# First loads and ones of the 1024-token heads in the stage before; transposes, reciprocals and a buffer clear later in their order

## The edit

A new class `HeadsFirst` holds the tiles of q, k and v of the 1024-token heads, so that they exist already in the stage that makes the inputs. There GpSimd fills the rows of ones, and SyncE issues the load of batch 0 (24 loads of q and k parts, two of v, and the bias rows for the edge heads) at the third round, ahead of that round's stores. In `many_heads_attention` the transposes of the maxima move behind the second half of the second pass and the mixing, `LAG` grows by one step for these heads, and the reciprocals of the sums come two steps later relative to it. In the first attention, GpSimd arms the first piece of the clear before its loop over batches and the second piece behind the gather of edge rows.

```diff
...
             if search:
                 search.prepare(pool)
             pool.tensor_copy(xs[:], m.xnT[:, 0, :]).then_inc(S["staged"], 1)
+            if routed:
+                aim_spare(pool, zeros, zeroed, cleared, 0)
             for b in range(1, B):
-                if routed:
-                    pool.wait_ge(S["staged"], b)
-                    aim_spare(pool, zeros, zeroed, cleared, b - 1)
-                    pool.wait_ge(zeroed, b + 1)
                 pool.wait_ge(S["v_made"], b)
                 pool.tensor_copy(xs[:], m.xnT[:, b, :]).then_inc(S["staged"], 1)
             if search:
                 search.gather(pool)
+            if routed:
+                for k in range(1, ROUTED_TILES // STEP_TILES):
+                    aim_spare(pool, zeros, zeroed, cleared, k)
 
         @block.tensor
         def _(pe):
...
         return dram.rearrange("l c b n -> l c (b n)") if self.together else dram[b]
 
 
+class HeadsFirst:
+
+
+    def __init__(self, m, ctx, name, scratch, bias_parts=None):
+        self.scratch, self.bias_parts = scratch, bias_parts
+        self.qs, self.ks = (m.sb(f"{name}_{x}", [P, 8 * N], BF16, ctx) for x in ("qs", "ks"))
+        self.vs = m.sb(f"{name}_vs", [P, 1, N // P, 8 * SLOT], F32, ctx)
+        self.cleared, self.biased = (m.nc.alloc_semaphore(f"{name}_{x}") for x in ("cleared", "biased"))
+        self.qk_loaded, self.v_loaded = ([m.nc.alloc_semaphore(f"{name}_{x}_loaded{s}") for s in range(2)] for x in ("qk", "v"))
+
+    def clear(self, pool):
+        last = STACK + (6 if self.bias_parts is not None else 3)
+        for rows in (self.qs, self.ks):
+            pool.memset(rows[STACK:last, :].bitcast(F32), TWO_ONES).then_inc(self.cleared, 1)
+
+    def load_qk(self, sp, b, s, loaded):
+        for parts, dram, slots in ((self.qs, self.scratch.q, Q_PART), (self.ks, self.scratch.k, K_PART)):
+            for slot, level in enumerate(slots):
+                rows = slice(slot * HD, (slot + 1) * HD)
+                to, src = parts[rows, 4 * s * N:4 * (s + 1) * N], dram[b, level].rearrange("(g r) n -> r g n", r=HD)[:, 4 * s:4 * (s + 1), :]
+                if parts is self.qs:
+                    to, src = to.rearrange("r (c j n) -> r c j n", c=2, j=4), src.rearrange("r j (c n) -> r c j n", c=2)
+                else:
+                    to = to.rearrange("r (j n) -> r j n", j=4)
+                sp.dma_start(to, src).then_inc(loaded, 16)
+
+    def load_v(self, sp, b, s):
+        cols = slice(s * 4 * SLOT, (s + 1) * 4 * SLOT)
+        sp.dma_start(self.vs[:, 0, :, cols], self.scratch.v[b, :, :, cols]).then_inc(self.v_loaded[s], 16)
+
+    def load(self, sp):
+        for s in range(2):
+            self.load_qk(sp, 0, s, self.qk_loaded[s])
+            if s == 0:
+                sp.wait_ge(self.cleared, 2)
+                if self.bias_parts is not None:
+                    sp.dma_start(self.ks[STACK:STACK + 3, :], self.bias_parts.rearrange("l h n -> l (h n)")).then_inc(self.biased, 16)
+            self.load_v(sp, 0, s)
+
+
 class HeadsEarly:
 
 
...
     G = R if whole else 1
     HP = min(4, 512 // CH) if whole else 1
     GR = 4 // HP
-    LAG = T + (6 if whole else 2)
+    LAG = T + (6 if whole else 3)
     NUSES = CPB * (UC // G + 1)
     LOADS = 2 * len(Q_PART) * 16
     assert NUSES % 2 == 0 and SLOTS % 2 == 0
...
         if early is not None:
             qs, ks, vs, cleared, qk_loaded, v_loaded = early.qs, early.ks, early.vs, early.cleared, early.qk_loaded, early.v_loaded
         else:
-            qs, ks = (sb(x, [P, 8 * NBUF * n], BF16) for x in ("qs", "ks"))
-            vs = sb("vs", [TN, 1, T, 8 * SLOT])
-            cleared = m.sem(f"{name}_cleared", ctx)
-            qk_loaded = [m.sem(f"{name}_qk_loaded{s}", ctx) for s in range(2)]
-            v_loaded = [m.sem(f"{name}_v_loaded{i}", ctx) for i in range(2)]
+            qs, ks, vs, cleared, qk_loaded, v_loaded = first.qs, first.ks, first.vs, first.cleared, first.qk_loaded, first.v_loaded
         prob = [sb(f"prob{i}", [TN, HP * CH]) for i in range(2 * GR)]
         mx, mrest, mparts = sb("mx", [TN, UC]), sb("mrest", [TN, UC]), sb("mparts", [TN, 3, UC], BF16)
         mrows = [sb(f"mrows{c}", [UC, 3, TN], BF16) for c in range(NROW)]
...
                     for c in range(CPB):
                         rows(b, c)
             else:
-                for s in range(2):
-                    load_qk(0, s, qk_loaded[s])
-                    if s == 0:
-                        sp.wait_ge(cleared, 2)
-                        if bias_parts is not None:
-                            sp.dma_start(ks[STACK:KB, :], bias_parts.rearrange("l h n -> l (h n)")).then_inc(biased, 16)
-                    load_v(0, s)
                 for g in range(2 * B):
                     b, s = g // 2, g % 2
                     rows(b, s * NH)
                     if 1 <= g < 2 * B - 1:
 
                         sp.wait_ge(scored, 4 * g * NH * T)
-                        load_qk((g + 1) // 2, (g + 1) % 2, qk_loaded[(g + 1) % 2])
+                        first.load_qk(sp, (g + 1) // 2, (g + 1) % 2, qk_loaded[(g + 1) % 2])
                     for h in range(1, NH):
                         rows(b, s * NH + h)
                     if 1 <= g < 2 * B - 1:
                         sp.wait_ge(kept, g * NH)
-                        load_v((g + 1) // 2, (g + 1) % 2)
+                        first.load_v(sp, (g + 1) // 2, (g + 1) % 2)
                     if 1 <= g <= len(later):
                         later[g - 1].load(sp)
             if ahead is not None:
...
         @block.tensor
         def _(pe):
             if bias_parts is not None:
-                pe.wait_ge(biased, 16)
+                pe.wait_ge(first.biased, 16)
 
             def wait(sem, value):
 
...
                         second_pass(of, place, range(GR // 2))
                     for u in units[R // 2::G] if G == 1 else ():
                         first_pass(range(u, u + G))
-                    turned, at_ = behind(b, k, 1)
-                    if at_ % T == T - 1 and turned is not None:
-                        turn_maxima(turned, at_ // T)
                     if of is not None:
                         second_pass(of, place, range(GR // 2, GR))
                     of, place = behind(b, k, LAG + 1)
                     if of is not None:
                         mix(of, place)
+                    turned, at_ = behind(b, k, 1)
+                    if at_ % T == T - 1 and turned is not None:
+                        turn_maxima(turned, at_ // T)
 
             over_batches(pe, emit)
 
         @block.gpsimd
         def _(pool):
-            if early is None:
-                for rows in (qs, ks):
-                    pool.memset(rows[STACK:KM, :].bitcast(F32), TWO_ONES).then_inc(cleared, 1)
             for one in later:
                 one.clear(pool)
                 pool.wait_ge(one.cleared, 2)
...
                         if not whole and over(b) and place // T >= NH:
                             divide_chunk(of, place // T)
                     if not whole:
-                        of, place = behind(b, k, LAG + 4)
+                        of, place = behind(b, k, LAG + 6)
                         last_half = over(b) and place == SLOTS - 1
                         if of is not None and place % (NH * T) == NH * T - 1 and not last_half:
                             invert(of, place // (NH * T))
...
             for r in range(R):
                 i, n, CH, NC, TN, T = size_of(r)
                 b, p = ROUNDS[r][1], r % 2
+                if r == 2:
+                    sp.wait_ge(stored[0], 48)
+                    first.load(sp)
                 sp.wait_ge(v_kept, r + 1)
                 to = scratch[i].v.rearrange("b p t c -> p b (t c)") if i else scratch[i].v[b]
                 values = v[0:TN, p, 0:T * HEADS * SLOT]
...
         def _(pool):
             for p in range(2):
                 pool.memset(v[:, p, :].rearrange("p (t d) -> p t d", d=SLOT)[:, :, HD:SLOT], 1.0).then_inc(ones, 1)
+            pool.wait_ge(ones, 2)
+            first.clear(pool)
 
         @block.tensor
         def _(pe):
...
             sp.dma_start(bvs[:], bv.rearrange("(o c) -> o c", o=1).broadcast_to((P, C))).then_inc(loaded, 16)
             for b in range(B):
                 sp.wait_ge(stored, b * 48 + 96)
+                if b == 2:
+                    first.load(sp)
                 for i, dram in enumerate((scratch.q, scratch.k)):
                     sp.wait_ge(split, 2 * b + i + 1)
                     sp.dma_start(scratch.batch(dram, b).rearrange("l p n -> p l n"), parts[i][:, b % 2, :].rearrange("p (l n) -> p l n", l=3)).then_inc(stored, 16)
...
```

(17 more changed lines are left out.)

## The computation

```python
x = x + conv_attention(group_norm(x))            # one head over 1024 positions
x = x + scaled_attention(group_norm(x))          # three scales, 8 heads of 16 channels
t = to_tokens(x)                                 # (4, 1024, 128)
t = t + causal_attention(layer_norm(t))
t = t + experts_16(layer_norm(t))                # top 2 of 16, rows gathered by expert
t = t + edge_attention(layer_norm(t))            # 8 heads of 16, bias per key from edges
t = t + experts_8(layer_norm(t))

# scaled_attention, for the scales 1, 2 and 4 (1024, 256 and 64 positions):
xs = avg_pool(x, scale)
q, k, v = split(pointwise(depthwise3x3(xs)));  q, k = q + pos(xs), k + pos(xs)
out = softmax(q @ k.T / 4) @ v                   # per head
# edge_attention:
scores = q @ k.T / 4 + column_bias               # 8 heads, 1024 tokens
out = softmax(scores) @ v
```

## Where the time went without the edit

| | |
|---|---|
| time, median of 3 (lowest to highest) | 2174.21 us (2174.08 to 2174.77) |
| profiled execution, time | 2176.39 us |
| profiled execution, span | 2174.5 us |
| TensorE matmul busy | 1697.2 us (78%) |
| VectorE busy | 1394.9 us (64%) |
| ScalarE busy | 993.9 us (46%) |
| GpSimd busy | 257.5 us (12%) |
| mean granted TensorE clock | 0.878 |

### Its profile

The page is one execution under the profiler, slowest core; times in us unless marked ns, Lnnn a source line. Parts: engine busy times, 40 slices in busy tenths (PEclk is TensorE's granted clock), DMA queues, the critical chain, the costliest instruction groups (busy, mean ns, idle before and its releaser), DMA issues. The chain is left out here.

```text
span 2174.5 us, 29801 instructions
## 1 busy us (share of the span) xinstructions
PE 1697.2 (78%) x9116; PEld 849.6 (39%) x9116; DVE 1394.9 (64%) x2755; ACT 993.9 (46%) x1816; POOL 257.5 (12%) x273
## 2 busy tenths in 40 slices
PE   4959597698899996485877189633899999976698
PEld 3747344122222222233555178621222222226476
DVE  4733488687888866616677234365888788845666
ACT  2525233165666672202444166423366666662243
POOL 1010100200001000000022545401000000000000
PEclk9979798699999996587998589856799999996799
DMA  2260024528333200004000132217222222200000
GB/s 83 101 117 0 17 97 157 78 35 124 75 54 59 50 11 2 28 2 123 1 21 20 40 105 63 70 45 235 37 51 51 50 50 50 50 14 1 20 0 39
DMA packets 114817, 120.85 MB, mean 56 GB/s; under 512 B 22980, under 2 KB 88972, under 8 KB 113692
## 3 DMA queue, kind: packets, MB, share of 16 engines
q1 hardware_dynamic: 101118, 102.07, 21.0%
q0 software_dynamic: 13600, 17.58, 2.6%
HBM read 77.38 MB, written 41.75 MB: 55 GB/s over the span
## 5 line engine op out<-in xcount | busy, mean ns | idle before, releaser
L924 ACT ACTIVATE heads_prob<-heads_t_bank 128x512 f32<-128x512 f32 (+1 forms) x1064 | 554.4, 600 | 422.0 <-PE heads_t_bank L842 421.4
L943 DVE TENSOR_REDUCE heads_mx<-heads_n_bank 128x1 f32<-128x1024 f32 (+2 forms) x536 | 624.6, 1206 | 159.4 <-PE heads_n_bank L823 156.2
L823 PE MATMUL heads_n_bank<-heads_ks,heads_qs 96*128 96x512 bf16 (+1 forms) x1024 | 329.0, 405 | 78.4 <-DMA heads_ks<-bias_parts 29.9
L842 PE MATMUL heads_t_bank<-heads_qs,heads_ks 99*128 99x512 bf16 (+1 forms) x1024 | 312.9, 385 | 15.4 <-DMA heads_qs<-heads_mrows 9.4
L856 PE MATMUL heads_o_bank<-heads_prob,heads_vs 128*32 128x512 f32 x2048 | 276.2, 612 | 0.2
L823 PEld LDWEIGHTS heads_n_bank<-heads_ks,heads_qs 96*128 96x128 bf16 (+1 forms) x1024 | 78.3, 99 | 372.6 <-issue 138.5
L842 PEld LDWEIGHTS heads_t_bank<-heads_qs,heads_ks 99*128 99x128 bf16 (+1 forms) x1024 | 96.0, 98 | 197.2 <-ACT heads_prob L924 95.8
L2203 DVE TENSOR_TENSOR experts_hidT<-experts_gate,experts_hp_bank 128x256 f32<-128x256 f32 x80 | 33.7, 421 | 108.6 <-ACT experts_gate L2180 101.9
L2305 DVE SCALAR_TENSOR_TENSOR x_channels<-experts_o_bank,combine,x_channels 128x128 f32 (+1 forms) x256 | 72.1, 344 | 40.8 <-PE experts_o_bank L2261 39.7
L2147 PE MATMUL experts_hp_bank<-experts_xT,experts_w_now 128*128 128x128 f32 x640 | 92.6, 290 | 5.3 <-ACT experts_w_now L2185 3.0
L1132 PE MATMUL in_c_bank<-padded,scale_diag 128*128 128x512 f32 (+1 forms) x198 | 84.5, 586 | 5.1 <-ACT scale_diag L1164 5.1
(11 more groups left out here) (329 smaller groups left out, 2329.8 us busy)
## 6 DMA issues: line engine op xcount, KB each, us to landing
edges_text<-edges_targets SPq DMA_DIRECT2D x16, 512.0 KB, 3.6
heads_wide<-heads_inverse_d POOLq DMA_DIRECT2D x14, 512.0 KB, 8.0
heads_qs<-scale_q_parts SPq DMA_DIRECT2D x48, 128.0 KB, 4.6
heads_ks<-scale_k_parts SPq DMA_DIRECT2D x48, 128.0 KB, 6.8
heads_qs<-edge_q_parts SPq DMA_DIRECT2D x48, 128.0 KB, 4.5
heads_ks<-edge_k_parts SPq DMA_DIRECT2D x48, 128.0 KB, 6.5
routed_x<-attn_zeros SPq DMA_DIRECT2D x2, 2600.0 KB, 16.0
experts_xs<-routed_x SPq DMA_DIRECT2D x16, 325.0 KB, 3.4
```

The costliest lines, as they stand in the source:

```text
L823: last = pe.matmul(ps[0:TN, at_:at_ + CH], query(b, slice(0, KB), s, h, j, t * TN, TN), key(b, slice(0, KB), s, j, i * CH, CH), start=True ...
L842: last = pe.matmul(t_ps[i][0:TN, first:first + CH], key(of, slice(0, KM), c // NH, j, t * TN, TN), query(of, slice(0, KM), c // NH, c % NH ...
L924: act.activation(to[:], t_ps[score_bank(of, place, g)[0]][0:TN, 0:HP * CH], ACT.Exp, scale=scale).then_inc(exped, 1)
L943: dve.tensor_reduce(mx[:, u % UC:u % UC + G], scores, AX.X, ALU.max, negate=True).then_inc(first_used, 1)
```

## Timing with the edit

The edit saved 2.7% of the run time.

| | before | after |
|---|---|---|
| time, median of 8 (lowest to highest) | 2174.49 us (2169.58 to 2184.67) | 2117.48 us (2112.4 to 2124.26) |
| ratio to before, 95% interval | | 0.9729 (0.9705 to 0.9753) |
| profiled execution, time and span | 2176.39 and 2174.5 us | 2110.78 and 2108.9 us |
| mean granted TensorE clock | 0.878 | 0.884 |

The kernel is 57 us faster.

The account below looks back on a forecast made before the run. TensorE was taken to set the pace inside both 1024-token loops. The terms -21 - 24 + 14 - 30 sum to -61 us, giving 2113 us, between 2090 and 2140.

Parts of the forecast that it names:

- The first attention: First attention: TensorE's 21.5 us wait for GpSimd's copy of the third batch goes once the second clear is armed later: -21.
- The scale heads' first load: Start of the scale heads: 25.1 us of TensorE waiting for first keys; the VectorE-paced convolution stage has room: -24.
- The edge heads' first load: Edge heads' input stage: load ahead of batch 2's stores, stage ends near 1535 instead of 1506 us: +14, a loss.
- The loops: Both 1024-token loops: later transposes and inversions hide half of 59 us of TensorE and VectorE waits: -30.
- The longer lag: Both 1024-token loops: second pass one step later, adding about 2 us a stage.
- The way to a slower kernel: Input stages stretch (+14, +4), transposes hold VectorE (+10), first attention's wait moves to VectorE's searches: near 2195 us; slower 0.03.

## Afterwards

### Why the prediction was right, and where its steps were off

The forecast was 2113 us, 61 us less than before; measured are 2117.48 us, 57 less. The sum came out, but two of its four terms were off by 6 to 10 us, and one reading behind the loops' term and one behind the first load's were wrong. That the errors in part cancelled is luck.

**Main cause.** TensorE stands less, in three places: a stop in the first attention, the recurring stops in the loops over 1024 tokens, and the wait for the first load of the scale heads. With GpSimd's order in the first attention put back alone, the kernel took 2140.77 us, so that part is worth 23 us. With the transposes alone put back it took 2138.3 us, and with the reciprocals alone back at three steps 2138.88 us, so each is worth 21 us on top of the other. With the reciprocals moved back by three steps, to two behind the keeping of the sums, it took 2175.73 us, and the whole gain was gone. (The intervals of these runs are some 10 us to either side; the traces' stages bear each out.) The scale heads' early load was put back by no run; its worth is read from the traces. In the traces, which differ by 65.6 us in all, the first attention gives 23.7, the start of the scale heads 13.7, and the loops 36. Against these stands a loss: without the edge heads' early load the kernel takes 2107.93 us, so this part of the change costs 9.6 us.

**The first attention: -21 forecast, -23.7 in the traces.** GpSimd's copy that waited for the clear's transfer was read as pure loss, from one row: 21.5 us of TensorE's idle time before it. That held. The 2 us on top fit the clock: granted 0.54 over the 20 us of the stop and 0.82 over the next 15 in the kernel before, 1.00 in both stretches after. The two stretches before (start and end, length, busy us of TensorE, of its weight loads, VectorE, ScalarE and GpSimd with counts; granted clock; DMA share; GB/s):

```profile
115.00:135.00 20.00, 0.00 (x0) 0.00 (x0) 2.46 (x4) 0.09 (x1) 0.81 (x2) 0.54 0.86 159
135.00:150.00 15.00, 13.96 (x71) 10.02 (x72) 5.58 (x27) 5.27 (x6) 0.43 (x1) 0.82 1.11 177
```

**The scale heads' first load: -24 forecast, -13.7 measured, mis-sized.** The row gave 25.1 us of idle time before the first scores, and the whole of it was taken as the wait for the load. It began, though, at TensorE's last matmul of the stage before, and the end of that stage, with its last stores, lies in it. After the change 11.9 us of idle time still stand there. What could go was 25.1 - 11.9 = 13.2 us. The convolution stage did take in the load without growing, as forecast: from its first memset on GpSimd to the next stage's the time stays the same within 0.6 us (125.8 before, 125.3 after). The reason given was wrong, though: VectorE was said to pace that stage, but up to its last matmul TensorE is busy 111.81 of 112.38 us there and VectorE 96.72:

```profile
254.92:367.30 112.38, 111.81 (x330) 56.41 (x330) 96.72 (x102) 40.07 (x62) 1.84 (x2) 0.98 0.27 102
```

Room for the load there was among the transfers: the last columns give a DMA share of 0.27 and 102 GB/s.

**The edge heads' first load: +14 forecast, +10.95 in the traces.** The forecast was that the load stands ahead of stores on which the stage ends, and that held. In the trace after, batch 2's stores are issued at 1450.45 us, behind 17 us of issuing the load; the transfers run at 146 GB/s until about 1460 and at 360 GB/s from 1461, when the stores come through; batch 3's are issued at 1469.39. (The Trainium skill, "DMA: Bandwidth & Descriptors", section "Queues, rings and completion order", says that each DMA engine takes the descriptors of one ring in ring order; the trace agrees, with that step from 146 to 360 GB/s.) The input stage grew from 54.1 to 80.4 us, and the 15.4 us between its end and the first scores went: 26.3 - 15.4 = 10.9. The same edit is a gain in the convolution stage, because there the load is issued by 312.8 us and the last stores only at 350.9; here the load is issued until 1450.4 and the last stores queue up behind it.

**The loops: -30 forecast, -36 in the traces, a term too small by 6** (-14.2 in the three scale heads, -22.1 in the edge heads with the projection behind them). Half of 59 us of waits was forecast to reach the end; the share of a half was a guess. Both waits went nearly whole: from 30.0 to 2.3 us before the transposes, from 29.2 to none for the sums. That VectorE's wait reaches TensorE only in part held: with the reciprocals at three steps VectorE waits 36.1 us and TensorE 19.1 more than without. But the parts do not add up as the forecast added them. All with the longer lag, half a batch of the scale heads takes 48.3 us with the late reciprocals and early transposes, 50.3 with the late transposes and reciprocals at three steps, and 46.9 with both; in the kernel before it takes 50.3. Late transposes gain nothing there while the sums are awaited after three steps, since TensorE then waits before the next first passes instead (10.3 us in four half batches, 4.3 in the changed kernel).

**The longer lag was priced wrongly.** It was put down as a cost of 2 us a stage. With the lag alone put back the kernel took 2208.96 us, 91 us more than the changed kernel and 34 more than the one before, with 73 us of waiting for the rows of maxima. So the late transposes and reciprocals need it, and without it the change would have been a loss. Of the 17 waits 14 end 3 to 9 us behind the issue of a broadcast of reciprocals; whether the late transposes or the late reciprocals need the longer lag, no run separates. Since the change moves all three together the forecast's sum was not hurt by this.

**The way to a slower kernel** was put at 2195 us; its own terms (14, 4 and 10 us on 2174) give 2202. Only the first of them came, at 10.95: the convolution stage did not grow, VectorE's wait for the transposes rose from 3.5 to 7.7 us and no more, and the first attention's wait went without another in its place.

**What was not foreseen.** In the second half of the first batch of the scale heads TensorE stands 14.4 us for rows of maxima; in the kernel before the longest such wait was 6.6 us. The rows wait behind the loads for the 256-token heads in SyncE's order of issue, and these take long:

```profile
459.12 11.64 SPq L645 DMA_DIRECT2D scale_qs<-scale_q_parts  x6
470.80 5.05 SPq L645 DMA_DIRECT2D scale_ks<-scale_k_parts  x6
475.89 0.78 SPq L646 DMA_DIRECT2D scale_vs<-scale_v  x1
476.72 3.46 SPq L774 DMA_DIRECT2D scale_qs<-heads_mrows  x2
```

VectorE has the rows ready at 473.3 us (the copy from 472.95), they are issued at 476.72, and TensorE stands until 493.73. The order of issue is that of the kernel before. New is that GpSimd's broadcast of the reciprocals, two steps later now, is issued at 453.37 us, together with these loads, where in the kernel before it had just landed (493.3) as they began (493.12). GpSimd waits 18.59 us for it. In the run with the reciprocals alone back at three steps it is issued at 448.17 and the wait is 7.56 us, as these two lines show, of the changed kernel and of that run:

```profile
472.66 2.34 POOL L913 TENSOR_TENSOR scale_out<-scale_out,heads_wide 128x1024 f32 x1 [18.59 <-DMA heads_wide<-heads_inverse_d]
456.44 2.35 POOL L913 TENSOR_TENSOR scale_out<-scale_out,heads_wide 128x1024 f32 x1 [7.56 <-DMA heads_wide<-heads_inverse_d]
```

There the same loads are issued in 13.3 us instead of 24.2, TensorE waits 1.0 us for the rows, and this half batch takes 49.0 us; in the changed kernel it takes 63.6, in the one before 58.45. So the later reciprocals, which help every later half batch, cost some 14 us in this one. That is why the scale heads gain less than the edge heads: with the reciprocals alone back at three steps their stretch is only 3.1 us longer than in the changed kernel, and that of the edge heads 21.8. How the transfers hold each other up is read from these rows and was not tried by itself.

### What to carry to other kernels

Before counting an engine's idle time as the price of a load, look where that idle time begins: the end of the stage before may be in it, and stays. A load moved into the stage before was free where it was issued well ahead of that stage's last stores in the same queue (38 us here); issued just ahead of them it held the stage's end up and cost more than it saved. Waits that share a pipeline are not worth the sum of their rows: take them away together, with the lag that the slower path then needs, and price each by putting it back from the finished kernel. Price it stage by stage, too: an order that helps the loop can hurt its first round, as the later reciprocals did.

### What the runs showed of the hardware

- A short stop of TensorE can cost more than its length: behind a stop of 3.85 us, with the reciprocals two steps behind, the granted clock was 0.74 over 5 us, and around one of 4.55 us, with the lag put back, it was 0.66 over 10 us, with a pair of 512-column matmuls at 1.03 us instead of 0.60. Behind a stop of 1.93 us in the kernel before, it stayed at 1.00:

```profile
640.00:645.00 5.00, 2.98 (x24) 0.78 (x16) 4.08 (x5) 2.19 (x6) 1.26 (x2) 1.00 0.03 7
```

  The full speed is 2.4 GHz, and 0.50, as before the first scores of the edge heads, is the lower level, 1.2 GHz. (The Trainium skill, "TensorE: Matmul & The Clock Gate", section "HAM oscillation — how this bites in real kernels", tells of a kernel that falls to the lower clock at every wait for a DMA; the run with the shorter lag agrees, with 0.66 around its wait.)
- The way of the sums of half a batch through DRAM takes about 10 us, from the end of their copy (650.2 us) to the reciprocal (660.2 us) with the reciprocals two steps behind, though each of the two transfers is only 16 KB.
